# Last image of a fused norm, attention and residual kernel: first half's factors spread by TensorE instead of rows through DRAM

## The chip, the cores and the metric

One core of a Trainium2 chip runs the whole program. The metric is device time in microseconds (us), from the first to the last instruction with what the launch adds around them; the median of three runs stands for a kernel.

## What is computed

```python
x = x + _L0_conv_ref(_gn(x), accumulators)          # group norm, then a log-sum-exp product per position
x = x + _L1_conv_ref(_gn(x), ...)                   # group norm, then attention over the 1024 positions
# _L1_conv_ref, per image:
nf = x / max(||x||, 1e-12);  A = softmax(5 * (nf @ adj_w @ nf.T - max))
h = A @ (x @ affine_w.T + affine_b)
h = (h - mean(h)) / sqrt(var(h) + 1e-5) * ln_g + ln_b   # mean and variance over the 128 channels
h = where(h >= 0, h, 0.01 * h)
```

There are 32 images of 32 x 32 positions with 128 channels, all in float32.

## The kernel before

The images lie in SBUF as `X`, channels on the partitions and 1024 positions along a row. The first 240 us compute the first layer; then the attention runs image by image (`b` from 0 to 31), each in 16 units (`k`): two halves of 512 positions (`e`), each with eight blocks of 128 keys. In a unit TensorE makes one block of logits (three products, line 1206) and, four units behind (`LAG`), adds one block to the output (`attend`); ScalarE takes the exponential (`weights`, lines 602 and 603) into a ring of four slots `SL`, and VectorE splits it into two parts (lines 926, in the units of `CAST`, and 928), which `attend` waits for. Every engine's order is written out by hand: each `attention()` is a list of "in unit k do this", and semaphores hold the engines to one another.

The finished output of an image (`out_of`, the left half of a pair of rooms) has still to be normalised over its channels, which lie on the partitions, and that is done during the next two images. `moments` (line 1219) sums the output and its squares with TensorE; `deviation_roots` (ScalarE, 622 and 628) and `inverse_deviations` (VectorE, 936 to 944) make two rows of factors per image, 1/sigma and mean/sigma; `put_rq` (317) sends them to DRAM and `load_rq` (329, 330) brings each back spread over all 128 partitions; `scale_output` (GpSimd, 442 and 444) multiplies and subtracts; `affine` (ScalarE, 632) applies gain and bias; `leaky` (VectorE, 948); `add_residual` (GpSimd, 450) adds the image, and `store` (337) sends it out. One queue, SP's, issues all these DMAs in program order: for each `b` first `store(b - 2)`, then `put_rq(b - 1)` and `load_rq(b - 1)`.

In the last image (31) the order differs. The moments of image 30 are summed in unit 5, their roots stand in unit 6 on ScalarE and their inverses in unit 7 on VectorE. The first half of image 31 has rows of its own (`last_qms`), moments in unit 14, and goes through DRAM and GpSimd like the others. The second half is closed by `closing()`: TensorE spreads the mean and the mean square over the partitions at once (1334), ScalarE takes a logarithm and an exponential (658, 660), VectorE refines and applies them (984 to 995), ScalarE applies gain and bias (662), and VectorE finishes both halves (997 to 1008). SP stores the first half when 1008 is done, and behind it the second (363).

VectorE's order at the end, which the change rewrites most:

```python
leaky(B - 2)                                                   # 948
last_out = last_out - SL[1]                                    # 984
SL[0] = (SL[0] * -0.5) * last_y ; SL[0] = SL[0] * last_y       # 986, 989
last_y = (SL[0] + 1.5) * last_y ; last_sq = last_out * last_y  # 991, 995
# waits for ScalarE's 662, then
last_out = max(0.01 * last_out, last_out) ; xv += last_out     # 997, 1001
# waits for ScalarE's 632 on the first half, then
out_of(31) = max(0.01 * out, out) ; xv += out_of(31)           # 1004, 1008
```

Of the kernel before, what the change touches and what calls it, by code (L numbers as in the profile page):

```python
# [13 lines left out]
P = 128  # L14
# [50 lines left out]
def build(nc, x, acc, adj_w, aff_w, aff_b, ln_g, ln_b, out, norm_rows, factor_rows):  # L65
    ctx = ExitStack()
    with ctx:
# [144 lines left out]
        last_rq_loaded = sem("last_rq_loaded")  # L212
# [4 lines left out]
        residual_added = sem("residual_added")  # L217
        last_steps = sem("last_steps")
        last_spread = sem("last_spread")
        last_centred = sem("last_centred")  # L220
        last_added = sem("last_added")
# [18 lines left out]
        LAST = 7  # L240
        last_out, last_sq = [pairs[(B - 1) % 2][:, t, HW:2 * HW] for t in (0, 1)]
        last_y = SQ[:, HW:2 * HW]
# [22 lines left out]

        def means_of(b):
            return NU[:, :] if b < B - 1 else SQ[:, 0:HW]
# [20 lines left out]
        def _(sp):  # L288
# [26 lines left out]
            def put_rq(b):  # L315
                sp.wait_ge(q_steps, 4 * (b + 1))
                sp.dma_start(factor_rows[b, :, 0:width(b)].rearrange("t (q n) -> q t n", q=Q), rows_of(b)[0:P:32, :, :])\
                    .then_inc(q_kept, 16)

            def load_rq(b):  # L320
                sp.wait_ge(q_kept, 16 * (b + 1))
                if b == B - 1:
                    sp.wait_ge(nTl_ready, B)
                elif b:
# [3 lines left out]
                loaded = rq_loaded if b < B - 1 else last_rq_loaded  # L328
                sp.dma_start(fac_of(b), factor_rows[b, 1:2, 0:width(b)].broadcast_to([P, width(b)])).then_inc(loaded, 16)
                sp.dma_start(means_of(b), factor_rows[b, 0:1, 0:width(b)].broadcast_to([P, width(b)])).then_inc(loaded, 16)  # L330

            def store(b):
                if b < B - 1:
                    sp.wait_ge(residual_added, b + 1)
                else:
                    sp.wait_ge(last_added, 1)
                sp.dma_start(out[b, :, 0:width(b)], X[:, place(b), 0:width(b)]).then_inc(stored, 16)
# [4 lines left out]
            def attention():  # L342
# [3 lines left out]
                for b in range(-2, B + 2):  # L346
# [12 lines left out]
                    if b == B - 1:  # L359
# [26 lines left out]
        def _(pool):  # L386
# [50 lines left out]
            def scale_output(b):  # L437
                if b < B - 1:
                    pool.wait_ge(rq_loaded, 32 * (b + 1))
                else:  # L440
                    pool.wait_ge(last_rq_loaded, 32)
                pool.tensor_tensor(fac_of(b), out_of(b), fac_of(b), ALU.mult).then_inc(output_weighted, 1)  # L442
                pool.wait_ge(output_weighted, b + 1)
                pool.tensor_tensor(fac_of(b), fac_of(b), means_of(b), ALU.subtract).then_inc(output_centred, 1)
# [7 lines left out]
            def attention():  # L452
# [14 lines left out]
                scale_output(B - 1)  # L467
                add_residual(B - 2)

# [8 lines left out]
        def _(act):  # L478
# [171 lines left out]
            def closing():  # L650
# [5 lines left out]
                act.wait_ge(last_spread, 1)  # L656
# [4 lines left out]
                act.wait_ge(last_centred, 2)  # L661
                act.activation(last_out, last_sq, ACT.Identity, bias=lbc[:, :], scale=gcol[:, :]).then_inc(affine_done, 1)
                affine(B - 1)

            def attention():
                opening()
                for b in range(B):
                    for k in range(UN):
# [21 lines left out]
                        if k == (8 if b < B - 1 else 6) and b:  # L690
                            deviation_roots(b - 1)
# [43 lines left out]
        def _(dve):  # L735
# [245 lines left out]
            def closing():  # L981
                leaky(B - 2)
                dve.wait_ge(last_spread, 2)
                dve.tensor_tensor(last_out, last_out, SL[1], ALU.subtract).then_inc(last_centred, 1)
                dve.wait_ge(last_steps, 2)
                dve.scalar_tensor_tensor(out=SL[0], in0=SL[0], scalar=-0.5, in1=last_y, op0=ALU.mult, op1=ALU.mult)\
                    .then_inc(last_steps, 1)
                dve.wait_ge(last_steps, 3)
                dve.tensor_tensor(SL[0], SL[0], last_y, ALU.mult).then_inc(last_steps, 1)
                dve.wait_ge(last_steps, 4)  # L990
                dve.scalar_tensor_tensor(out=last_y, in0=SL[0], scalar=1.5, in1=last_y, op0=ALU.add, op1=ALU.mult)\
# [11 lines left out]
                dve.wait_ge(affine_done, B + 1)  # L1003
                dve.scalar_tensor_tensor(out=out_of(B - 1), in0=out_of(B - 1), scalar=SLOPE, in1=out_of(B - 1),
                                         op0=ALU.mult, op1=ALU.max).then_inc(leaky_done, 1)
                dve.wait_ge(leaky_done, B)
                xv = X[:, place(B - 1), half(0)]
                dve.tensor_tensor(xv, xv, out_of(B - 1), ALU.add).then_inc(last_added, 1)

            def attention():  # L1010
                opening()
                for b in range(B):
                    for k in range(UN):
# [32 lines left out]
                        if k == (10 if b < B - 1 else 7) and b:  # L1046
# [99 lines left out]
        def _(pe):  # L1146
# [179 lines left out]
            def closing():  # L1326
# [3 lines left out]
                n = 2 * B - 1  # L1330
                spread = Dm[:, 0:1].broadcast_to([P, P])
# [119 lines left out]
```

## Time and profile before

| | us |
|---|---|
| median of 3 runs | 1120.37 |
| lowest and highest run | 1118.96, 1120.86 |
| span of the profiled execution | 1118.2 |
| TensorE busy in it | 1034.9 (93%) |
| ScalarE busy | 911.4 (82%) |
| VectorE busy | 804.3 (72%) |
| GpSimd busy | 536.2 (48%) |

Of the profiled execution only the span is listed, from the first to the last instruction; the median lies 2.2 us above it, which holds what lies around the span and the difference from run to run. A busy share is an average over the span; the end of the span, after TensorE's last block, is read from the chain of waits and from the timelines.

### The profile page before, as it was taken

Reading aid. Unit: us, or ns where it says so; the run is one execution under the profiler, and the core shown is the slowest. Engines: PE = TensorE matmul, PEld = TensorE weight load, DVE = VectorE, ACT = ScalarE, POOL = GpSimd, SP = SyncE. Lnnn points to the kernel's source line nnn. Section 1 sums busy time; section 2 is a strip of 40 time slices with the busy share of each in tenths; the row PEclk is TensorE's granted clock in tenths of the full one; section 3 lists DMA queues with packets and bytes.
Section 4 is the critical chain, followed back from the end, with each engine's and each line's share of the span. In section 5 each row is a group of like instructions: output and inputs, shape, how many; then the busy total and the mean of one; then the engine's idle time right before and its main releaser. Section 6 shows DMA issues by size and latency. Waiting matters only on the chain.

```text
span 1118.2 us, 19802 instructions
## 1 busy us (share of the span) xinstructions
PE 1034.9 (93%) x7144; PEld 784.9 (70%) x7144; DVE 804.3 (72%) x1385; ACT 911.4 (82%) x1703; POOL 536.2 (48%) x267
## 2 busy tenths in 40 slices
PE   1199999968999999999999999999999999999994
PEld 0055555546887877777777777777777788777772
DVE  7723555578777777777777777777777777777776
ACT  1699999538888888888888888888888888888784
POOL 0044455503355555555555555555555555555543
PEclk9999999969999999999999999999999999999998
DMA  8989999730122222222322222223222222222213
GB/s 358 397 330 403 411 404 406 312 151 19 57 77 77 77 76 77 76 76 76 105 104 96 101 107 96 95 80 100 86 77 77 76 76 76 77 77 77 76 57 115
DMA packets 33421, 159.13 MB, mean 142 GB/s; under 512 B 4268, under 2 KB 4904, under 8 KB 23080
## 3 DMA queue, kind: packets, MB, share of 16 engines
q1 hardware_dynamic: 33320, 157.82, 37.1%
q8 instruction: 59, 0.97, 0.4%
q14 instruction: 42, 0.34, 0.1%
HBM read 136.97 MB, written 20.83 MB: 141 GB/s over the span
## 4 chain that ended last, share of the span: by engine, by line
PE 84%; DMA 7%; DVE 4%; ACT 1%; issue 1%; POOL 1%; SPq 1%; POOLq 0%; ACTq 0%; DVEq 0%
PE PS L1207 22%; PE PS L1208 21%; PE PS L1209 21%; PE PS L1225 5%; DMA Wt<-acc 4%; PE PS L1184 4%; PE PS L1174 4%; PE PS L1219 2%; PE PS L1195 2%; DMA X<-x 2%; DVE st L751 2%; PE PS L1213 2%; DMA NU<-factor_rows 0%; SPq L294 0%; PE PS L1240 0%
## 5 line engine op out<-in xcount | busy, mean ns | idle before, releaser
L928 DVE TENSOR_TENSOR Pl<-PS,Ph 128x512 fp32r<-128x512 f32 x512 | 348.1, 690 | 183.6 <-ACT PS L603 178.7
L602 ACT ACTIVATE Ph<-PS 128x512 fp32r<-128x512 f32 x384 | 235.0, 612 | 94.8 <-PE PS L1209 92.1
L603 ACT ACTIVATE PS<-PS 128x512 f32<-128x512 f32 x512 | 305.7, 611 | 7.9 <-PE PS L1209 7.9
L1207 PE MATMUL PS<-Ph,hh 128*128 128x512 f32 x512 | 206.4, 403 | 0.3 <-DVE Pl L928 0.3
L1208 PE MATMUL PS<-Pl,hh 128*128 128x512 f32 x512 | 200.0, 391 | 0.0
L1207 PE MATMUL PS<-uTh,nTh 128*128 128x512 f32 x512 | 199.9, 390 | 0.0
L1209 PE MATMUL PS<-uTh,nTl 128*128 128x512 f32 x512 | 199.6, 390 | 0.0
L1208 PE MATMUL PS<-uTl,nTh 128*128 128x512 f32 x512 | 199.6, 390 | 0.0
L1209 PE MATMUL PS<-Ph,hl 128*128 128x512 f32 x512 | 199.5, 390 | 0.0
L425 POOL TENSOR_TENSOR hl<-X,hh 128x1024 fp32r<-128x1024 f32 (+1 forms) x33 | 77.2, 2339 | 195.4 <-ACT hh L587 169.1
L408 POOL TENSOR_TENSOR LL<-LL 128x512 f32<-128x512 f32 x64 | 82.6, 1290 | 137.5 <-ACT LL L500 137.5
L1207 PEld LDWEIGHTS PS<-Ph,hh 128*128 128x128 f32 x512 | 96.2, 188 | 46.7 <-issue 25.9
L450 POOL TENSOR_TENSOR X<-X 128x1024 f32<-128x1024 f32 x31 | 74.4, 2400 | 102.0 <-DVE X L948 102.0
L850 DVE TENSOR_TENSOR X<-PS,X 128x512 f32<-128x512 f32 x64 | 44.3, 692 | 95.7 <-PE PS L1195 95.7
L1207 PEld LDWEIGHTS PS<-uTh,nTh 128*128 128x128 f32 x512 | 96.2, 188 | 20.8
L1209 PEld LDWEIGHTS PS<-Ph,hl 128*128 128x128 f32 x512 | 96.1, 188 | 20.5
L1209 PEld LDWEIGHTS PS<-uTh,nTl 128*128 128x128 f32 x512 | 96.1, 188 | 20.5
L1208 PEld LDWEIGHTS PS<-uTl,nTh 128*128 128x128 f32 x512 | 96.1, 188 | 20.3
L1208 PEld LDWEIGHTS PS<-Pl,hh 128*128 128x128 f32 x512 | 96.3, 188 | 17.5
L492 ACT ACTIVATE ET<-X,NB,RS 128x128 f32<-128x128 f32 x256 | 104.3, 483 | 1.7 <-DVE NB L820 1.7
L442 POOL TENSOR_TENSOR X<-X 128x1024 f32<-128x1024 f32 (+1 forms) x32 | 76.8, 2401 | 43.5 <-DMA NU<-factor_rows 42.1
L926 DVE CAST Ph<-PS 128x512 fp32r<-128x512 f32 x128 | 87.4, 683 | 3.0 <-ACT PS L603 3.0
(136 smaller groups left out, 1595.5 us busy)
## 6 DMA issues: line engine op xcount, KB each, us to landing
Wt<-acc SPq DMA_DIRECT2D x64, 1024.0 KB, 7.5
out<-X SPq DMA_DIRECT2D x38, 512.0 KB, 2.6
X<-x SPq DMA_DIRECT2D x16, 1024.0 KB, 19.7
SQ<-norm_rows SPq DMA_DIRECT2D x31, 512.0 KB, 3.7
X<-factor_rows SPq DMA_DIRECT2D x31, 512.0 KB, 4.1
NU<-factor_rows SPq DMA_DIRECT2D x31, 512.0 KB, 5.0
X<-out SPq DMA_DIRECT2D x7, 512.0 KB, 5.8
out<-X SPq DMA_DIRECT2D x2, 256.0 KB, 2.4
```

Of the source, the lines that this page charges most:

```text
L408: pool.tensor_tensor(LL[:, c % 2, 0, :], LL[:, c % 2, 0, :], LL[:, c % 2, 1, :], ALU.subtract)\
L425: return pool.tensor_tensor(hl_.rearrange("p t c -> p (t c)"), hf_, hh_.rearrange("p t c -> p (t c)").bitcast(F32), ALU.subtract)
L442: pool.tensor_tensor(fac_of(b), out_of(b), fac_of(b), ALU.mult).then_inc(output_weighted, 1)
L450: pool.tensor_tensor(xv, xv, out_of(b), ALU.add).then_inc(residual_added, 1)
L492: act.activation(ET[:, g % 2, b, :], X[:, b, g * GP:(g + 1) * GP], ACT.Exp, bias=NB[:, b:b + 1], scale=RS[:, b:b + 1]).then_inc(exps_ready, 1)
L602: act.activation(Ph[:, g % RING, :], sl, ACT.Exp, scale=SHARP)
L603: act.activation(sl, sl, ACT.Exp, scale=SHARP).then_inc(weights_ready, 1)
L926: dve.tensor_copy(Ph[:, r, :], SL[r]).then_inc(weights_cast, 1)
L928: dve.tensor_tensor(Pl[:, r, :], SL[r], Ph[:, r, :].bitcast(F32), ALU.subtract)\
L1207: pe.matmul(out_, lh, rh, start=start, stop=False)
L1208: pe.matmul(out_, lh, rl, start=False, stop=False)
L1209: return pe.matmul(out_, ll, rh, start=False, stop=stop)
```

## The change

For the first half of image 31 the factors no longer leave SBUF. TensorE spreads each of the two rows over the partitions: four products of 128 columns, whose stationary operand is one column of the identity repeated 128 times, into the ring's slots `SL[2]` (1/sigma) and `SL[3]` (mean/sigma). VectorE multiplies and subtracts, reading the slots in PSUM, where GpSimd had done so from SBUF. ScalarE squares the reciprocal root (`last_y2`), so that VectorE's three refining steps become two. Gain and bias of the second half go from ScalarE (662) to a VectorE tensor_scalar. GpSimd adds the first half's residual, VectorE the second's. The stores of the two halves wait for two semaphores. `put_rq`, `load_rq` and `scale_output` of image 31 are gone. Roots and inverses of image 30's moments move one unit forward, to units 5 and 6; their sums on TensorE stay in unit 5.

```diff
@@ SP
+            def store_last():
+                for e, added in ((0, first_added), (1, last_added)):
+                    sp.wait_ge(added, 1)
+                    sp.dma_start(out[B - 1, :, half(e)], X[:, place(B - 1), half(e)]).then_inc(stored, 16)
...
-                for b in range(-2, B + 2):
+                for b in range(-2, B + 1):
...
-                    if b == B - 1:
-                        put_rq(b)
-                        load_rq(b)
-                sp.wait_ge(last_steps, LAST)
-                sp.dma_start(out[B - 1, :, half(1)], X[:, place(B - 1), half(1)]).then_inc(stored, 16)
+                store_last()
@@ GpSimd
-                scale_output(B - 1)
                 add_residual(B - 2)
+
+                pool.wait_ge(first_leaky, 1)
+                xv = X[:, place(B - 1), half(0)]
+                pool.tensor_tensor(xv, xv, out_of(B - 1), ALU.add).then_inc(first_added, 1)
@@ ScalarE, closing
-                act.wait_ge(last_spread, 1)
+                act.wait_ge(last_spread, 2)
...
-                act.wait_ge(last_centred, 2)
-                act.activation(last_out, last_sq, ACT.Identity, bias=lbc[:, :], scale=gcol[:, :]).then_inc(affine_done, 1)
-                affine(B - 1)
+                act.wait_ge(last_steps, 2)
+                act.activation(last_y2, last_y, ACT.Square).then_inc(last_steps, 1)
+                act.wait_ge(first_centred, 1)
+                act.activation(out_of(B - 1), fac_of(B - 1), ACT.Identity, bias=lbc[:, :], scale=gcol[:, :])\
+                    .then_inc(affine_done, 1)
@@ ScalarE, attention
-                        if k == (8 if b < B - 1 else 6) and b:
+                        if k == (8 if b < B - 1 else 5) and b:
                             deviation_roots(b - 1)
@@ VectorE, closing
+                dve.wait_ge(last_spread, 1)
+                dve.tensor_tensor(fac_of(B - 1), out_of(B - 1), SL[2], ALU.mult).then_inc(first_weighted, 1)
                 leaky(B - 2)
-                dve.wait_ge(last_spread, 2)
+                dve.wait_ge(last_spread, 3)
                 dve.tensor_tensor(last_out, last_out, SL[1], ALU.subtract).then_inc(last_centred, 1)
-                dve.wait_ge(last_steps, 2)
-                dve.scalar_tensor_tensor(out=SL[0], in0=SL[0], scalar=-0.5, in1=last_y, op0=ALU.mult, op1=ALU.mult)\
+                dve.wait_ge(last_spread, 4)
+                dve.wait_ge(first_weighted, 1)
+                dve.tensor_tensor(fac_of(B - 1), fac_of(B - 1), SL[3], ALU.subtract).then_inc(first_centred, 1)
+
+                dve.wait_ge(last_steps, 3)
+                dve.scalar_tensor_tensor(out=SL[0], in0=SL[0], scalar=-0.5, in1=last_y2, op0=ALU.mult, op1=ALU.mult)\
                     .then_inc(last_steps, 1)
-                dve.wait_ge(last_steps, 3)
-                dve.tensor_tensor(SL[0], SL[0], last_y, ALU.mult).then_inc(last_steps, 1)
                 dve.wait_ge(last_steps, 4)
-                dve.scalar_tensor_tensor(out=last_y, in0=SL[0], scalar=1.5, in1=last_y, op0=ALU.add, op1=ALU.mult)\
+                dve.scalar_tensor_tensor(out=SL[0], in0=SL[0], scalar=1.5, in1=last_y, op0=ALU.add, op1=ALU.mult)\
                     .then_inc(last_steps, 1)
...
-                dve.tensor_tensor(last_sq, last_out, last_y, ALU.mult).then_inc(last_centred, 1)
+                dve.tensor_tensor(last_sq, last_out, SL[0], ALU.mult).then_inc(last_centred, 1)
                 dve.wait_ge(affine_done, B)
-                dve.scalar_tensor_tensor(out=last_out, in0=last_out, scalar=SLOPE, in1=last_out, op0=ALU.mult,
-                                         op1=ALU.max).then_inc(last_steps, 1)
-                dve.wait_ge(last_steps, 6)
+                dve.scalar_tensor_tensor(out=out_of(B - 1), in0=out_of(B - 1), scalar=SLOPE, in1=out_of(B - 1),
+                                         op0=ALU.mult, op1=ALU.max).then_inc(first_leaky, 1)
+                dve.wait_ge(last_centred, 2)
+                dve.tensor_scalar(last_out, last_sq, gcol[:, :], lbc[:, :], ALU.mult, ALU.add).then_inc(last_scaled, 1)
+                dve.wait_ge(last_scaled, 1)
+                dve.scalar_tensor_tensor(out=last_sq, in0=last_out, scalar=SLOPE, in1=last_out, op0=ALU.mult,
+                                         op1=ALU.max).then_inc(last_scaled, 1)
+                dve.wait_ge(last_scaled, 2)
                 xv = X[:, place(B - 1), half(1)]
-                dve.tensor_tensor(xv, xv, last_out, ALU.add).then_inc(last_steps, 1)
...
+                dve.tensor_tensor(xv, xv, last_sq, ALU.add).then_inc(last_added, 1)
@@ VectorE, attention
-                        if k == (10 if b < B - 1 else 7) and b:
+                        if k == (10 if b < B - 1 else 6) and b:
                             inverse_deviations(b - 1)
@@ TensorE, closing
+                def spread_first(t, w):
+                    for q in range(Q):
+                        last = pe.matmul(SL[w][:, q * QH:(q + 1) * QH], ident[:, 32 * q:32 * q + 1].broadcast_to([P, P]),
+                                         last_qms[:, t, :], start=True, stop=True)
+                    last.then_inc(last_spread, 1)
+
+                def spread_last(v, w):
+                    pe.wait_ge(output_taken, 4 * B - 1 + w)
+                    pe.matmul(SL[w], Dm[:, 0:1].broadcast_to([P, P]), v, start=True, stop=True).then_inc(last_spread, 1)
+
+                pe.wait_ge(q_steps, 4 * B)
+                spread_first(1, 2)
+                spread_last(last_sq, 0)
+                spread_last(last_out, 1)
+                spread_first(0, 3)
```

## Rows read from the trace of the kernel before

**Rows 1.** The page's first line: the span.

```profile
span 1118.2 us, 19802 instructions
```

**Rows 2.** Chain of waits, its last 28 us: start us, us, engine, tile, line.

```profile
1090.82 2.17 DMA factor_rows<-X
...
1103.38 1.25 ACT X L632
...
1104.65 1.23 DVE X L948
1105.88 0.60 DVE X L984
...
1107.12 0.71 DVE PS L989
...
1107.86 0.70 DVE SQ L991
...
1108.58 2.62 DVE X L995
...
1111.23 0.82 ACT X L662
...
1112.08 0.70 DVE X L997
...
1114.13 0.69 DVE X L1008
```

**Rows 3.** Timeline of GpSimd: start us, us, engine, line, operation, out<-in [idle before].

```profile
1087.82 2.40 POOL L450 TENSOR_TENSOR X<-X 128x1024 f32<-128x1024 f32 x1 [5.83 <-DVE X L948]
...
1104.69 2.32 POOL L442 TENSOR_TENSOR X<-X 128x512 f32<-128x512 f32 x1 [1.34 <-DMA SQ<-factor_rows]
...
1108.31 2.34 POOL L450 TENSOR_TENSOR X<-X 128x1024 f32<-128x1024 f32 x1
```

**Rows 4.** Timeline of SP's queue: start us, us of issuing, line, DMA.

```profile
1070.11 0.57 SPq L317 DMA_DIRECT2D factor_rows<-X  x1
1071.87 0.33 SPq L329 DMA_DIRECT2D X<-factor_rows  x1
...
1090.25 0.35 SPq L337 DMA_DIRECT2D out<-X  x1
...
1110.67 4.52 SPq L337 DMA_DIRECT2D out<-X  x2
1115.24 0.67 SPq L363 DMA_DIRECT2D out<-X  x1
```

**Rows 5.** Timeline of VectorE in units 6 and 7 of image 31.

```profile
1086.52 1.22 DVE L948 SCALAR_TENSOR_TENSOR X<-X 128x1024 f32<-128x1024 f32 x1
1087.66 0.69 DVE L926 CAST Ph<-PS 128x512 fp32r<-128x512 f32 x1
1088.38 0.69 DVE L928 TENSOR_TENSOR Pl<-PS,Ph 128x512 fp32r<-128x512 f32 x1
...
1090.37 0.42 DVE L944 TENSOR_TENSOR X<-PS,X 128x256 f32<-128x256 f32 x1
```

**Rows 6.** Timeline of TensorE: block 7's first product, and the two spreads.

```profile
1090.04 0.39 PE L1207 MATMUL PS<-Ph,hh 128*128 128x512 f32 x1
...
1101.59 1.98 PE L1334 MATMUL PS<-X,Dm 128*128 128x512 f32 x4 [0.69 <-ACT X L653]
```

**Rows 7.** Timeline of ScalarE: unit 6, and the output's last half.

```profile
1084.80 0.60 ACT L602 ACTIVATE Ph<-PS 128x512 fp32r<-128x512 f32 x1 [0.56 <-PE PS L1209]
...
1100.94 0.60 ACT L653 ACTIVATE X<-PS 128x512 f32<-128x512 f32 x1 [1.78 <-PE PS L1209]
```

**Rows 8.** Chain of waits: eight products of 128 columns, two instructions each.

```profile
1054.62 1.78 PE PS L1225 x16
```

**Rows 9.** Instructions of line 883: ns min/median/max, first and last start.

```profile
L883 DVE TENSOR_SCALAR X<-X,RS,NB x16: 803/805/808, 244.2 to 1047.5; 128x1024 f32<-128x1024 f32 x16
```

**Rows 10.** By windows: us, busy us PE, PEld, DVE, ACT, POOL, then granted clock.

```profile
1106.00:1108.00 2.00, 0.00 (x0) 0.00 (x0) 1.93 (x4) 0.00 (x0) 1.92 (x2) 1.00 0.04 8
```

More of the change, by code:

```diff
@@ L217, in build @@
         residual_added = sem("residual_added")
+        first_weighted = sem("first_weighted")
+        first_centred = sem("first_centred")
+        first_leaky = sem("first_leaky")
+        first_added = sem("first_added")
         last_steps = sem("last_steps")
@@ L220, in build @@
         last_centred = sem("last_centred")
+        last_scaled = sem("last_scaled")
         last_added = sem("last_added")
@@ L237, in norms_of @@
             return OO[0] if b == 1 else W0
-        LAST = 7
         last_out, last_sq = [pairs[(B - 1) % 2][:, t, HW:2 * HW] for t in (0, 1)]
-        last_y = SQ[:, HW:2 * HW]
+        last_y, last_y2 = SQ[:, HW:2 * HW], SQ[:, 0:HW]
         def half(e):
@@ L321, in load_rq @@
                 sp.wait_ge(q_kept, 16 * (b + 1))
-                if b == B - 1:
-                    sp.wait_ge(nTl_ready, B)
-                elif b:
+                if b:
                     sp.wait_ge(output_centred, b)
@@ L327, in load_rq @@
                     sp.wait_ge(stat_steps, 5 * NS)
-                loaded = rq_loaded if b < B - 1 else last_rq_loaded
-                sp.dma_start(fac_of(b), factor_rows[b, 1:2, 0:width(b)].broadcast_to([P, width(b)])).then_inc(loaded, 16)
-                sp.dma_start(means_of(b), factor_rows[b, 0:1, 0:width(b)].broadcast_to([P, width(b)])).then_inc(loaded, 16)
+                sp.dma_start(fac_of(b), factor_rows[b, 1:2, :].broadcast_to([P, NPOS])).then_inc(rq_loaded, 16)
+                sp.dma_start(NU[:, :], factor_rows[b, 0:1, :].broadcast_to([P, NPOS])).then_inc(rq_loaded, 16)
             def store(b):
[L333 to L337, printed above, removed]
+                sp.wait_ge(residual_added, b + 1)
+                sp.dma_start(out[b, :, :], X[:, place(b), :]).then_inc(stored, 16)
+            def store_last():
+                for e, added in ((0, first_added), (1, last_added)):
+                    sp.wait_ge(added, 1)
+                    sp.dma_start(out[B - 1, :, half(e)], X[:, place(B - 1), half(e)]).then_inc(stored, 16)
             def bring_back(i):
@@ L437, in scale_output @@
             def scale_output(b):
[L438 to L441, printed above, removed]
+                pool.wait_ge(rq_loaded, 32 * (b + 1))
                 pool.tensor_tensor(fac_of(b), out_of(b), fac_of(b), ALU.mult).then_inc(output_weighted, 1)
                 pool.wait_ge(output_weighted, b + 1)
-                pool.tensor_tensor(fac_of(b), fac_of(b), means_of(b), ALU.subtract).then_inc(output_centred, 1)
+                pool.tensor_tensor(fac_of(b), fac_of(b), NU[:, :], ALU.subtract).then_inc(output_centred, 1)
             def add_residual(b):
@@ L1328, in closing @@
                     attend(g)
-                n = 2 * B - 1
-                spread = Dm[:, 0:1].broadcast_to([P, P])
-                for w, v in ((0, last_sq), (1, last_out)):
-                    pe.wait_ge(output_taken, 2 * n + 1 + w)
-                    pe.matmul(SL[w], spread, v, start=True, stop=True).then_inc(last_spread, 1)
+                def spread_first(t, w):
[11 more added lines that the diff above has]
+                spread_first(0, 3)
             def attention():
```

12 lines of the change are left out of this document (1 added, 11 removed).

## Prediction

> **What bounds the kernel now.** I read the span first [rows 1], then the chain of waits over its last 28 us, then each engine's timeline over the same stretch. For most of the span the chain is TensorE's products, which the change does not touch. In the last image the chain leaves TensorE. It goes through VectorE's inverses of image 30's moments, SP's DMA of the factor row (issued 1090.82, landed 2.17 us later), the broadcast loads and GpSimd's scaling, then to ScalarE's affine of image 30 at 1103.38, VectorE's leaky until 1105.88, and from there along VectorE to 1114.82 [rows 2]. TensorE was done with the output by 1100.9, when ScalarE began to take it [rows 7]. So what counts is when affine(30) can start, VectorE's 8.94 us from 1105.88 to 1114.82, and the stores behind them. The reader should see in rows 2 that one entry of that stretch, L995, takes 2.62 us, where its like, L984, takes 0.60. GpSimd's L450 ran from 1108.31 to 1110.65 beside it [rows 3], and L995 ended 0.55 us after that. The mirror image is L442 on 512 columns: it began at 1104.69, beside L948 of VectorE, and took 2.32, ending 1.13 us after L948 did [rows 2, 3]. Both VectorE instructions read two operands in SBUF. Whichever started second waited for the first. VectorE's instructions that read one operand in PSUM show no such wait.
>
> **Image 30's factors, one unit earlier.** ScalarE's two root steps move from behind unit 6's exponentials into the 0.56 us that it sits idle before them [rows 7]; with their issue pitch they overrun it by about 0.07, an estimate from that row. VectorE's four inverse steps (1089.07, where L928 ends, to 1090.80, 1.73 us [rows 5]) move in front of unit 7's cast, so they end near 1089.5, 1.26 us earlier. This buys almost nothing, because put_rq(30) stands behind store(29) on SP's queue. That store waits for GpSimd's L450 on image 29 (1087.82 to 1090.22 [rows 3]), which follows the unmoved leaky(29), and is issued at 1090.25 for 0.35 us [rows 4]. The row was issued at 1090.82, so at most it goes to 1090.69 with the 0.07 of delay counted: a gain of 0.13. Nor is it sure that it lands earlier: this one took 2.17 us with the store in front of it, the one of image 29 took 1.76 (issued 1070.11, its reader at 1071.87) with none [rows 2, 4]. If it trails the store's data, it lands 0.07 later. Bounds -0.13 and +0.07; I take 0, as the 2.17 says that the store sets the landing. The Trainium skill ("DMA: Bandwidth & Descriptors", Queues, rings and completion order) says that an engine of the DMA consumes its ring in order, which would make it +0.07 rather than -0.13; the trace's 2.17 against 1.76 agrees.
>
> **Its price on TensorE.** With the four steps ahead of them, unit 7's cast and split (0.72 and 0.69 [rows 5]) follow leaky's end (1087.81) and the 1.73 us: the split ends near 1090.95, where block 7's product started at 1090.04 [rows 6]. TensorE stalls by about 0.9 us in unit 11, and its end moves from 1100.9 to 1101.8. What hides that: ScalarE then squares and copies the last half until 1102.9, and affine(30) starts only at 1103.38. Left over: 0.5 us. If the stall went past 1.4 us, each further microsecond would be paid in full.
>
> **Removed.** Image 31's row to DRAM, both loads, and GpSimd's two instructions (L442's 2.32 and one more). None is on the chain, but they hold GpSimd, so that L450 on image 30 starts only at 1108.31. Without them it starts when leaky(30) ends, 1105.95, and is done by 1108.35, next to VectorE instructions that read PSUM: the wait inside L995 goes (2.62 to 0.60). The refining step L989 (0.74 with its gap) goes, and the trip to ScalarE for gain and bias (L995's end to L997's start, 0.88) goes [rows 2].
>
> **Added on TensorE.** Two spreads of four products, 8 instructions each, at 1.78/16 = 0.111 us [rows 8]: 0.89 us each. The wait for the inverses of image 31 is met: those were done before block 15's split. The first spread ends near 1102.7, VectorE's product takes 0.69 and is over at 1103.4, ahead of leaky(30) at 1104.65. The spreads of the square and the output take 1.98 [rows 6], to 1104.5, and the fourth ends at 1105.4; VectorE wants it at 1106.48. So these cost nothing with 1.1 us of cover. ScalarE's added Square is the third of three instructions of 0.60 [rows 7] behind affine(30)'s end at 1104.63: 1106.43, ahead of its reader at 1107.08. The clock was still 1.00 in 1106 to 1108 [rows 10], 2.4 us after TensorE's last product, so nothing here runs at the lower level.
>
> **The end, step by step**, from leaky(30)'s end at 1105.88 [durations from rows 2]. Subtract the mean (like L984, 0.60): 1106.48. Subtract on the first half, PSUM (new, 0.60): 1107.08. First refining step (as long as from 1106.48 to L989's start, 0.64): 1107.72. Second (L991's 0.70, taken as L989's pitch 0.74): 1108.46. Product with the PSUM slot (0.60): 1109.06; ScalarE's affine of the first half (0.82, from 1107.18) is done by then. First leaky: 0.70, the next instruction starts after 0.61, at 1109.67. Tensor_scalar: half of L883's 0.805 and a little, 0.42 [rows 9]: 1110.09. GpSimd's add on the first half could start at 1109.83. No row shows a tensor_scalar beside GpSimd; if it does not hold GpSimd, the add is over near 1111.1, if it does, at 1110.09 + 1.13 = 1111.22 (L442's rest behind L948). Bounds 0 and 0.13; I take the 0.13, the nearest row being L442's. The Trainium skill ("SBUF — State Buffer", Who interferes with whom) says that a VectorE instruction in a two-port mode, tensor_scalar among them, locks GpSimd out as well; no run here shows it yet; by it the later end is right. Second leaky reads SBUF alone and is held by the add, ending 0.55 behind it (as L995 did): 1111.77. Residual add, 0.71: 1112.48. Against 1114.82 that is 2.34 us less.
>
> **The store.** Before, the second half's DMA was issued at 1115.24, 0.40 us behind the first half's, which waited for L1008 ahead of it in the queue [rows 4]. Now the first goes out near 1111.25 and the last at 1112.50: 2.74 us earlier; with the first one's data out of the way I take 0.1 off its landing (bounds 0 and 0.2). Sum: 2.34 + 0.40 + 0.1 = 2.84 us. Span 1118.2 to 1115.4; on the median, 1120.37 to 1117.5.
>
> **The rivals.** First, the order of the lock: if VectorE's second leaky and add both get through ahead of GpSimd, VectorE is done near 1111.5, but the first half's add ends about 1112.65 and the second store queues 0.4 behind the first: 1113.1 instead of 1112.5, hence 1118.1. For it: these instructions come 0.02 us apart. Against it: GpSimd's request is there 0.3 us before the second leaky. Chance 0.15. Second, TensorE's stall in units 7 to 11 runs on, because VectorE has no idle time to catch up: at 3 us instead of 0.9 it passes the cover by 1.6, giving 1119.1. Against it: the four steps are only moved, not added, and VectorE's work is caught up by unit 8. Chance 0.09. Third, on the slower side: the 0.9 us stall drops TensorE's clock to its lower level (1.2 for 2.4 GHz). What TensorE does from 1090.04 to the output's end at 1100.9, 10.9 us [rows 6, 7], would take twice that from 1090.95, to 1112.7; the square with its hand-over (0.65), the pair of spreads (twice 1.98) and the last one (twice 0.89) follow, and VectorE could subtract only near 1119.1 instead of 1106.48, so 12.6 - 2.84 later than before: 1130.1. It decides as soon as the stall is long enough for a drop; against it, an idle stretch of 0.69 [rows 6] and one of over 2 us [rows 10] leave the clock at 1.00. Chance 0.04. Fourth, the earlier factors do help and affine(30) starts 1.2 us sooner: 1116.3. Against it stands the store in front of them. Chance 0.07. My forecast gets 0.65.
>
> **How the numbers follow.** A measurement of this kernel can tell about 0.2%, 2.24 us, from no change: the lines are 1118.13 and 1122.61. The forecast's bounds (0.2 on the factors, 0.13 on the lock, 0.1 on the landing) and the spread of the runs shown (1.9 us between three, so some 0.7 on a median) leave about a tenth of its 0.65 above 1118.13. Faster: 0.58 of it, 0.07 of the fourth, about half of the first rival: 0.70. Same: the rest of these and the second: 0.25. Slower: 0.05, the third with a little for what I do not see. The range takes in the first, second and fourth rivals with half the spread of a median: 1116.0 to 1119.4.
>
> **What would show it.** Right: GpSimd's L450 on image 30 at about 1105.9, the product that stood at L995 at 0.6 to 0.7 us, second leaky stretched to about 1.5 us, put_rq(30) no more than 0.15 us earlier, a stall of TensorE near 1090, last store about 2.7 us earlier. Wrong: affine(30) starting later than 1103.5 (then TensorE's end or the DMA is at fault), VectorE waiting for the fourth spread, or a granted clock under 1.00 before 1104.

## The result and the profile after

The change makes the kernel faster: medians 1116.22 us against 1120.02 (six runs each), ratio 0.9968 with a 95% interval of 0.9953 to 0.9983. That is 3.6 us by the ratio, between 1.9 and 5.3; the forecast was 2.84. Two later measurements of the same kernel gave 0.9961 (0.9944 to 0.9977) and 0.9972 (0.9959 to 0.9985).

The span of the profiled execution after, from its page; its own time was 1118.71 us, the slowest of its six runs:

```profile
span 1117.0 us, 19831 instructions
```

Against [rows 1] that is only 1.2 us less, and the reason is ahead of the change. Up to unit 5 of image 31 every engine has the same instructions in both kernels, yet image 30's moments, the first piece below, start anywhere from 1081.1 to 1087.2 us in the fourteen profiles of this study; the three latest starts belong to three kernels that ran on one chip. Nearly all of this arises in the first 290 us: image 0's moments already start anywhere from 285.5 to 292.3 us, and from there to image 30's it takes 794.9 to 796.8 us in all fourteen. A few microseconds of each profile are not the change's. So profiles are compared here from that start on, in a stretch called **the last stage**: from the first of the eight instructions of image 30's moments (four products, L1218; 1082.17 before, 1084.04 after) to the end of the span. It lasts 36.03 us before and 32.96 after.

Chain of waits of the kernel after, start us, us, engine, tile, line; the lines that answer to [rows 2]:

```profile
1084.04 0.99 PE PS L1218 x8
...
1089.69 2.41 POOL X L442
...
1092.11 0.34 SPq L331
...
1092.50 2.42 DMA factor_rows<-X
...
1104.98 1.25 ACT X L627
...
1107.39 0.68 DVE X L983
1108.07 0.60 DVE X L986
1108.67 0.62 DVE PS L989
...
1109.31 0.71 DVE PS L992
...
1110.05 0.69 DVE X L996
1110.73 0.60 DVE X L998
1111.34 0.47 DVE X L1001
...
1111.83 1.64 DVE X L1003
...
1113.49 0.69 DVE X L1007
```

The product that stood at L995 and took 2.62 us [rows 2] is L996 and takes 0.69. ScalarE's trip for gain and bias is L1001 with 0.47. One entry stands out: L1003, the second half's leaky, with 1.64 us, where the first half's, L998, takes 0.60. And the row of image 30's factors now leaves directly behind the store L331, which waits for GpSimd's L442: the chain no longer passes through VectorE's inverses.

GpSimd's timeline after, beside [rows 3], and SP's, beside [rows 4]:

```profile
1107.56 2.35 POOL L442 TENSOR_TENSOR X<-X 128x1024 f32<-128x1024 f32 x1 [2.61 <-DVE X L945]
1111.42 1.50 POOL L463 TENSOR_TENSOR X<-X 128x512 f32<-128x512 f32 x1 [1.51 <-DVE X L998]
```

```profile
1109.94 0.35 SPq L331 DMA_DIRECT2D out<-X  x1
1112.94 1.62 SPq L336 DMA_DIRECT2D out<-X  x2
```

The last line merges the stores of the two halves; its 1.62 us run from the start of the first issue to the end of the second. VectorE's tensor_scalar, from its timeline (the chain above counts only the 0.47 us until the next instruction could go on):

```profile
1111.25 0.54 DVE L1001 TENSOR_SCALAR X<-X,gcol,lbc 128x512 f32<-128x512 f32 x1
```

GpSimd's residual of image 30 is done at 1109.91, before the product L996 starts. Its add on the first half (L463) runs from 1111.42 to 1112.92, and VectorE's L1003 ends at 1113.47. The first half's store is issued at 1112.94, the second half's when VectorE has ended at 1114.18.

TensorE's timeline after in unit 11, beside [rows 6], and ScalarE's at the last output, beside [rows 7]:

```profile
1092.72 0.50 PE L1206 MATMUL PS<-Ph,hh 128*128 128x512 f32 x1 [0.65 <-DVE Pl L925]
```

```profile
1104.05 0.59 ACT L649 ACTIVATE X<-PS 128x512 f32<-128x512 f32 x1
1104.98 1.24 ACT L627 ACTIVATE X<-X,lbc,gcol 128x1024 f32<-128x1024 f32 x1 [0.34 <-POOL X L436]
```

The stall is there, released by VectorE's split (L925), and affine(30), L627, still waits for GpSimd, by 0.34 us. The same two waits are 0.97 and 0.56 us in the second profile of this kernel (c_after), 0.67 and 0.36 in the third (c_after5).

The last stage in pieces, worked out from the chains of each kernel (start of the moments; issue of image 30's row; start of affine(30); end of leaky(30); end of VectorE; end of the span):

| us | before | before, again | after | after, again | after, third |
|---|---|---|---|---|---|
| moments to issue of the row | 8.65 | 8.65 | 8.46 | 8.79 | 8.49 |
| row to affine(30) | 12.56 | 12.25 | 12.48 | 12.71 | 12.45 |
| affine(30) to leaky(30)'s end | 2.50 | 2.50 | 2.50 | 2.50 | 2.51 |
| leaky(30)'s end to VectorE's end | 8.94 | 8.93 | 6.70 | 6.70 | 6.70 |
| VectorE's end to the span's end | 3.38 | 3.15 | 2.82 | 2.73 | 2.54 |
| last stage | 36.03 | 35.48 | 32.96 | 33.43 | 32.69 |

The means are 35.76 and 33.03: 2.73 us saved, 2.24 of it in VectorE's sequence and 0.57 at the stores; the first two rows give 0.07 and -0.14, less than they scatter. VectorE's sequence comes out alike to 0.01 us every time, so a single profile tells a tenth of a microsecond there, where the medians need a whole one. The experiments below have one profile each, so a sequence is compared to a tenth and a whole stage only to some 0.7 us.

### The profile page after: what moved, and what is told of

It is laid out like the page before. It is cut to its first block, busy times and chain, and to the rows that moved or that the text cites. A ratio compares the mean times of both kernels' runs of the same rounds, so it can differ in the third digit from the quotient of the medians.

```text
span 1117.0 us, 19831 instructions
## 1 busy us (share of the span) xinstructions
PE 1036.2 (93%) x7160; PEld 785.7 (70%) x7160; DVE 803.7 (72%) x1386; ACT 911.7 (82%) x1703; POOL 534.7 (48%) x266
## 4 chain that ended last, share of the span: by engine, by line
PE 82%; DMA 9%; DVE 4%; ACT 2%; issue 2%; POOL 1%; SPq 1%; POOLq 0%; ACTq 0%; DVEq 0%
PE PS L1206 22%; PE PS L1207 21%; PE PS L1208 21%; DMA Wt<-acc 6%; PE PS L1224 5%; PE PS L1183 4%; PE PS L1173 3%; PE PS L1218 2%; DMA X<-x 2%; PE PS L1194 2%; DVE st L748 2%; PE PS L1212 1%; DMA NU<-factor_rows 0%; SPq L294 0%; PE PS L1239 0%
## 5 line engine op out<-in xcount | busy, mean ns | idle before, releaser
L925 DVE TENSOR_TENSOR Pl<-PS,Ph 128x512 fp32r<-128x512 f32 x512 | 348.0, 690 | 183.9 <-ACT PS L598 179.1
L442 POOL TENSOR_TENSOR X<-X 128x1024 f32<-128x1024 f32 x31 | 74.5, 2402 | 105.2 <-DVE X L945 105.2
L434 POOL TENSOR_TENSOR X<-X 128x1024 f32<-128x1024 f32 x31 | 74.6, 2405 | 41.0 <-DMA NU<-factor_rows 41.0
```

The source lines that it names most:

```text
L442: pool.tensor_tensor(xv, xv, out_of(b), ALU.add).then_inc(residual_added, 1)
L925: dve.tensor_tensor(Pl[:, r, :], SL[r], Ph[:, r, :].bitcast(F32), ALU.subtract)\
```

## The experiments

**The same kernel once more, twice, and the kernel before.**

> The changed kernel once more. The stage that the change touches, from the start of image 30's moments (the eight products of unit 5) to the end of the span, was 36.03 us before and 32.96 after. If that length belongs to the program and the rest of the medians' 3.80 us is difference from run to run, it comes again within 0.2 us (32.8 to 33.2), and the ratio is 0.9973, give or take 0.0015. If the change also made something ahead of that stage faster, the ratio stays at 0.9966 or lower and the stage's share of it is short by some 0.7 us.

> The changed kernel again, beside the two that follow. The instructions up to unit 5 of the last image are the same in all of these kernels, so the start of image 30's moments differs from run to run only by chance (1081.1 to 1084.2 us so far, ten profiles); the stage from there lasts 32.9 to 33.5 us (32.96 and 33.43 so far), leaky(30)'s end to VectorE's end 6.70 us. The ratio should lie between 0.9955 and 0.9980.

> The kernel before, once more, against itself. It tells how far the last stage of one and the same kernel differs from profile to profile: the stage from the start of image 30's moments to the end of the span was 36.03 us, leaky(30)'s end to VectorE's end 8.94, VectorE's end to the end of the span 3.38. If the stage is a property of the program, it comes again between 35.7 and 36.4, and the ratio is 1.000 within its interval. If single profiles scatter by a microsecond or more in it, the 3.07 us read from one pair of profiles is worth little.

They gave stages of 33.43, 32.69 and 35.48 us, in the table above, ratios of 0.9961, 0.9972 and, for before against itself, 1.0002 (0.9984 to 1.0021). The two stages of the changed kernel missed their narrow ranges by 0.2 us and so did before's; a whole stage scatters by some 0.7 us, through the broadcast loads and the end. The mean of the stage's gain (2.73 us) lies inside all three intervals of the ratio, towards their small end. The medians' surplus of about 1 us is not seen in the images ahead of the stage: from image 0's moments to image 30's it takes 795.2 and 795.4 us in the two profiles before and 795.5, 794.9 and 795.2 in the three after. What is left is the stretch up to image 0's moments, whose starts scatter by nearly 7 us; whether the surplus is all chance, these runs do not settle.

**Roots and inverses back in units 6 and 7.** This undoes the second part of the change alone.

```diff
-                        if k == (8 if b < B - 1 else 5) and b:
+                        if k == (8 if b < B - 1 else 6) and b:
                             deviation_roots(b - 1)
-                        if k == (10 if b < B - 1 else 6) and b:
+                        if k == (10 if b < B - 1 else 7) and b:
                             inverse_deviations(b - 1)
```

> The changed kernel with roots and inverses of image 30 back in units 6 and 7. Theory (SP's queue sets the row's issue, and the stall has cover): TensorE's stall in unit 11 (0.65 us idle) goes and its end comes 0.7 us earlier, but affine(30) waits for GpSimd anyway, which starts 0 to 0.3 us later; the stage of 32.96 us becomes 33.0 to 33.3. Rival (the earlier factors help by their full 1.3 us): 34.2. Rival (the stall costs its length): 32.2.

Stage 33.33 us, ratio 0.9973 (0.9959 to 0.9986). The row is issued 8.65 us after the moments, and affine(30) starts 12.54 later: within the scatter of the changed kernel. TensorE's first spread starts 18.55 us after the moments (at 1101.22) instead of 19.31 (at 1103.35), so the stall is gone, and nothing ends sooner. The move to units 5 and 6 neither gains nor costs beyond that scatter; both rivals fall.

**Image 30's row ahead of image 29's store.** In SP's program, `store(29)` moves behind `put_rq(30)` and `load_rq(30)`:

```diff
-                    if b >= 2:
+                    if 2 <= b < B - 1 or b == B:
                         store(b - 2)
...
                         put_rq(b - 1)
                         load_rq(b - 1)
+                    if b == B - 1:
+                        store(b - 2)
```

> The changed kernel with the DMAs of image 30's factors ahead of image 29's store on SP's queue. Theory: the row is issued as the inverses end, 1.1 us earlier, and lands 1.76 us after issue instead of 2.42, so GpSimd is done 1.8 us earlier; then affine(30) waits for ScalarE's copy of the last half, which TensorE's end sets, and starts only 0.34 us earlier; the stage becomes 32.6. Rival (the row's landing is not set by the store): unchanged, 32.96. Rival (TensorE's end and ScalarE's copy do not bind): 31.2.

Stage 32.51 us, 0.5 less than the changed kernel's mean; ratio 0.9959 (0.9945 to 0.9973). SP's queue in this kernel:

```profile
1089.22 0.56 SPq L317 DMA_DIRECT2D factor_rows<-X  x1
1090.96 0.33 SPq L326 DMA_DIRECT2D X<-factor_rows  x1
1091.33 0.43 SPq L327 DMA_DIRECT2D NU<-factor_rows  x1
1091.81 15.84 SPq L331 DMA_DIRECT2D out<-X  x2
```

The last line merges two stores; image 29's is the one issued at 1091.81. The row now leaves 7.33 us after the moments (8.46 to 8.79 in the changed kernel). Its reader L326 starts 1.74 us after the row's issue, against 2.42 to 2.44 with the store in front. So the store held the row both ahead of its issue and on its way. What was not foreseen is that the broadcast load L327 behind it becomes slower, 5.7 us instead of 4.7 to 5.0 in the changed kernel's profiles. Here the store is issued 0.5 us behind the load; that this slows it is not shown by one profile. And the gain ends where it was forecast to end; the chain leaves GpSimd for TensorE and ScalarE:

```profile
1101.10 0.24 PE PS L1210
...
1101.37 0.60 ACT X L650
1101.96 0.06 ACT X L651
...
1102.34 1.25 ACT X L629
```

affine(30), L629, now stands behind ScalarE's square and copy of the last output (L650, L651), which TensorE's last block released.

**A longer stall on TensorE.** Behind image 30's inverses in unit 6, VectorE makes five copies that nobody reads:

```diff
                             inverse_deviations(b - 1)
+                            if b == B - 1:
+                                for o in (ZB[:, half(0)], ZB[:, half(1)]):
+                                    dve.tensor_copy(o, W0)
+                                for o in (n2x, n2a, n2y):
+                                    dve.tensor_copy(o[:, :], W0[:, 0:QR])
```

> The changed kernel with five copies from PSUM added on VectorE behind image 30's inverses in unit 6, some 2.3 us of work that nobody reads. Theory: TensorE's stall grows from 0.7 to 3.0 us, its cover (0.34 us between ScalarE's copy and affine(30)) is used up, and about 1.95 us show: stage 34.9. Rival (there is more cover, or VectorE catches up): 33.0 to 33.5. Rival (a stall of this length drops TensorE's clock to its lower level): over 41.

Stage 36.29 us, 3.3 more than the changed kernel's and 1.4 more than the theory's 34.9; ratio to before 1.0002 (0.999 to 1.0014): the whole gain is gone. TensorE waited 2.83 us for unit 7's split, against 0.76 in the mean of the changed kernel's three profiles:

```profile
1093.48 0.50 PE L1211 MATMUL PS<-Ph,hh 128*128 128x512 f32 x1 [2.83 <-DVE Pl L925]
```

But the first spread starts 3.7 us later (23.13 us after the moments; 19.42 in that mean), 1.6 more than the stall grew. By windows, us, busy us of PE, PEld, DVE, ACT and POOL, then TensorE's granted clock:

```profile
1093.00:1094.00 1.00, 0.52 (x2) 0.47 (x3) 1.00 (x3) 0.00 (x0) 0.00 (x0) 1.00 0.00 0
1094.00:1095.00 1.00, 1.00 (x4) 0.81 (x4) 1.00 (x3) 0.00 (x0) 0.00 (x0) 0.64 0.41 115
1095.00:1096.00 1.00, 1.00 (x4) 0.71 (x4) 0.22 (x1) 0.20 (x1) 0.00 (x0) 0.50 1.15 291
1096.00:1097.00 1.00, 1.00 (x4) 0.81 (x3) 0.58 (x1) 1.00 (x3) 0.00 (x0) 0.50 0.88 307
1097.00:1098.00 1.00, 1.00 (x5) 0.76 (x4) 0.80 (x2) 0.38 (x1) 0.00 (x0) 0.65 0.79 324
1098.00:1099.00 1.00, 1.00 (x6) 0.82 (x5) 0.00 (x0) 0.86 (x2) 0.29 (x1) 1.00 0.03 12
```

The granted clock fell to 0.50, the lower of its two levels (1.2 GHz), shortly after TensorE had taken up work again, and came back to 1.00 about 3.5 us later while it was busy. From 1094.29 to 1097.70, eight products lie 0.43 us apart instead of 0.23: 8 x 0.20 is 1.6 us, which is what the theory lacked. So the cover is as small as forecast (3.7 us later at TensorE, 3.3 at the end: 0.4), the rival of more cover falls, and the clock rival is right that a stall can drop the clock and wrong on its price, because the clock rises again. The changed kernel's stalls of 0.65, 0.97 and 0.67 us left it at 1.00 in every window from 1088 to 1104.

**The product through PSUM, alone, in the kernel before.** The last refining step writes to the PSUM slot instead of SBUF:

```diff
-                dve.scalar_tensor_tensor(out=last_y, in0=SL[0], scalar=1.5, in1=last_y, op0=ALU.add, op1=ALU.mult)\
+                dve.scalar_tensor_tensor(out=SL[0], in0=SL[0], scalar=1.5, in1=last_y, op0=ALU.add, op1=ALU.mult)\
                     .then_inc(last_steps, 1)
...
-                dve.tensor_tensor(last_sq, last_out, last_y, ALU.mult).then_inc(last_centred, 1)
+                dve.tensor_tensor(last_sq, last_out, SL[0], ALU.mult).then_inc(last_centred, 1)
```

> The kernel before with one thing changed: the last refining step writes to the PSUM slot, so that the product that stood at L995 reads one operand in SBUF and one in PSUM. Theory (its 2.62 us were a wait for GpSimd's L450, because both read SBUF): the product takes 0.7 us, ScalarE's affine follows, and the next wait is VectorE's first leaky, which reads SBUF alone and is held until L450 ends; of the 1.93 us about 1.6 are left, stage 34.4 instead of 36.03. Rival (the wait was for the data or for ScalarE): unchanged, 36.0.

Stage 34.11 us. The medians (1119.49 against 1120.85, ratio 0.9983, 0.9961 to 1.0005) cannot tell it from none, the sequence can: leaky(30)'s end to VectorE's end took 7.37 us instead of 8.94, 1.57 less, where 1.6 was expected. Its chain:

```profile
1110.42 0.70 DVE X L995
...
1111.14 0.82 ACT X L662
...
1111.99 1.06 DVE X L997
```

and GpSimd's residual of image 30 in it:

```profile
1110.14 2.35 POOL L450 TENSOR_TENSOR X<-X 128x1024 f32<-128x1024 f32 x1
```

L995 starts 0.28 us after L450 and now does not wait; L997, which reads SBUF alone, does, until 0.56 us after L450's end at 1112.49. The 2.62 us were a wait for GpSimd.

**The spread alone, in the kernel before.** The first part of the change without the rest: TensorE spreads the first half's factors, VectorE multiplies and subtracts, `put_rq`, `load_rq` and `scale_output` of image 31 are left out; refining steps, gain and bias on ScalarE, residuals and stores are those of before. The first product stands ahead of leaky(30), the subtraction behind that of the second half.

```diff
-                scale_output(B - 1)
...
-                        put_rq(b)
-                        load_rq(b)
...
+                pe.wait_ge(q_steps, 4 * B)
+                spread_first(1, 2)
+                spread_first(0, 3)
...
+                dve.wait_ge(first_spread31, 1)
+                dve.tensor_tensor(fac_of(B - 1), out_of(B - 1), SL[2], ALU.mult).then_inc(first_weighted, 1)
...
+                dve.wait_ge(first_spread31, 2)
+                dve.wait_ge(first_weighted, 1)
+                dve.tensor_tensor(fac_of(B - 1), fac_of(B - 1), SL[3], ALU.subtract).then_inc(output_centred, 1)
```

> The kernel before with the first half's factors spread by TensorE and scaled on VectorE, GpSimd's scaling and image 31's DMAs gone; the second half, its gain and bias on ScalarE, the residuals on VectorE and the units of image 30's factors stay as before. Theory: GpSimd's L450 starts as leaky(30) ends, so the product at L995, which still reads SBUF alone, finds it done and takes 0.7 us; VectorE pays 0.6 us for the subtraction; stage 34.7, 1.3 us less than before. Rival (the gain of the change is that the rows no longer pass through DRAM, on the path that ends last): 33.5 or less. Rival (the lock is no matter): 36.6.

Stage 34.27 us, ratio 0.9991 (0.9971 to 1.0012), again not to be told from none by the medians; VectorE's sequence 7.61 us, 1.33 less than before where 1.3 was expected. Its product still reads two operands in SBUF and takes 0.70:

```profile
1109.95 0.70 DVE X L998
```

because GpSimd, without the first half to scale, is done in time:

```profile
1106.73 2.35 POOL L449 TENSOR_TENSOR X<-X 128x1024 f32<-128x1024 f32 x1 [2.61 <-DVE X L946]
```

So the two ways of taking the same wait away, with the rows through DRAM kept or gone, give 1.57 and 1.33 us. The DRAM path itself was not on the path that ends last; what counted was that the work behind it kept GpSimd busy until its residual met VectorE's product. The 0.24 between the two is what is left of the added subtraction (0.60) against the rest of the wait for L450 (0.36, as L997 still lost it above).

**The first half's residual on VectorE.**

```diff
-                pool.wait_ge(first_leaky, 1)
-                xv = X[:, place(B - 1), half(0)]
-                pool.tensor_tensor(xv, xv, out_of(B - 1), ALU.add).then_inc(first_added, 1)
...
                 dve.tensor_scalar(last_out, last_sq, gcol[:, :], lbc[:, :], ALU.mult, ALU.add).then_inc(last_scaled, 1)
+                dve.wait_ge(first_leaky, 1)
+                xv = X[:, place(B - 1), half(0)]
+                dve.tensor_tensor(xv, xv, out_of(B - 1), ALU.add).then_inc(first_added, 1)
```

> The changed kernel with the first half's residual added by VectorE instead of GpSimd. Theory: the second leaky, 1.63 us beside GpSimd's add, takes 0.7; the add costs VectorE 0.6; 0.4 us are left over, stage 32.55. Rival (nothing is held, the second leaky waited for its input): stage 33.6, the add's 0.6 on top.

Sequence 6.24 us instead of 6.70, stage 32.70, ratio 0.9973 (0.9948 to 0.9998). Chain, with the add at L1000 and the second leaky at L1002:

```profile
1111.48 0.46 DVE X L997
1111.94 0.60 DVE X L1000
1112.53 0.61 DVE X L1002
```

The leaky goes from 1.64 to 0.61, the add costs 0.60. The rest of its 1.64 was the wait for GpSimd, and an engine taken in to help cost 0.46 us more than doing the work on VectorE.

**The tensor_scalar from PSUM.**

```diff
-                dve.tensor_tensor(last_sq, last_out, SL[0], ALU.mult).then_inc(last_centred, 1)
+                dve.tensor_tensor(SL[1], last_out, SL[0], ALU.mult).then_inc(last_centred, 1)
...
-                dve.tensor_scalar(last_out, last_sq, gcol[:, :], lbc[:, :], ALU.mult, ALU.add).then_inc(last_scaled, 1)
+                dve.tensor_scalar(last_out, SL[1], gcol[:, :], lbc[:, :], ALU.mult, ALU.add).then_inc(last_scaled, 1)
```

> The changed kernel with the product of the second half written to PSUM, so that the tensor_scalar reads PSUM. Theory (a tensor_scalar from SBUF to SBUF holds GpSimd out): GpSimd's add takes 1.27 us instead of 1.50 though it starts beside the tensor_scalar, which itself takes 0.6 to 0.7 instead of 0.54; the second leaky ends 0.2 us earlier, stage 32.75. Rival (the 1.50 has another cause): the add still takes 1.50, stage 32.96 or a little more.

Sequence 6.46 us, stage 32.60, ratio 0.9956 (0.9938 to 0.9975). VectorE's tensor_scalar and GpSimd's add in this kernel:

```profile
1108.47 0.80 DVE L1001 TENSOR_SCALAR X<-PS,gcol,lbc 128x512 f32<-128x512 f32 x1
```

```profile
1108.63 1.26 POOL L463 TENSOR_TENSOR X<-X 128x512 f32<-128x512 f32 x1 [1.51 <-DVE X L998]
```

The add ran beside it unhindered, 1.26 us instead of 1.50, and the tensor_scalar itself took 0.80 instead of 0.54 (0.6 to 0.7 was expected): slower, but in the shadow of the add. In these profiles a tensor_scalar from SBUF does hold GpSimd out, one from PSUM does not.

**What beats the changed kernel.** First the inverses of image 30 in VectorE's unit 5, on top of the row ahead of the store:

```diff
-                        if k == (10 if b < B - 1 else 6) and b:
+                        if k == (10 if b < B - 1 else 5) and b:
                             inverse_deviations(b - 1)
```

> The changed kernel with the DMAs of image 30's factors ahead of the store, as in e4_row_ahead, and the four inverse steps one unit further ahead, in unit 5 of VectorE, where it sat idle for about a microsecond. Theory: TensorE's stall in unit 11 goes (block 7's split is ready just in time), the row leaves about 4.5 us earlier, and affine(30) waits for ScalarE's copy alone, 1.1 us earlier than in the changed kernel: stage 31.9. Rival (the stall only moves to unit 10, because unit 6's split is late): 32.5, as in e4_row_ahead.

Stage 31.47 us, ratio 0.9953 (0.9936 to 0.9969). TensorE's timeline shows no idle time from 1092 to 1106 any more; the row leaves 4.67 us after the moments, and affine(30), L629, follows ScalarE's copy directly:

```profile
1106.30 0.59 ACT X L651
1106.89 1.14 ACT X L629
```

Then, on top of that, image 30 out of the way before TensorE ends, and the residual on VectorE as above:

```diff
                 # ScalarE, closing
+                affine(B - 2)
                 act.wait_ge(attended, UN * B)
                 act.activation(last_sq, OO[1], ACT.Square).then_inc(output_taken, 1)
                 act.activation(last_out, OO[1], ACT.Copy).then_inc(output_taken, 1)
-                affine(B - 2)
                 # VectorE, closing
+                leaky(B - 2)
                 dve.wait_ge(last_spread, 1)
                 dve.tensor_tensor(fac_of(B - 1), out_of(B - 1), SL[2], ALU.mult).then_inc(first_weighted, 1)
-                leaky(B - 2)
```

> e9_inverses_unit5 with three more moves: affine(30) on ScalarE ahead of the wait for the last block, leaky(30) on VectorE ahead of the first half's product, and the first half's residual on VectorE (as in e5_add_on_dve). Theory: GpSimd is done with image 30 before TensorE ends, so the end now hangs on TensorE's last spread: VectorE subtracts on the first half about 1.65 us earlier than in the changed kernel, and the add gives 0.46 more: stage 31.0, about 2 us less than the changed kernel, ratio near 0.994. Rival (GpSimd is later than that, and affine(30) then delays the taking of the last output): stage 33 or more.

Stage 30.71 us, 2.3 less than the changed kernel and 5.0 less than before; ratio 0.995 (0.9933 to 0.9967), beside 0.9972 for the changed kernel on the same chip. The two intervals overlap, and against e9_inverses_unit5 the medians even stand the other way round (1115.52 to 1114.86). What tells these three apart is the stage, with one profile each for the last two: VectorE ends 27.9 us after the moments here, 28.8 in e9_inverses_unit5 and 30.1 to 30.7 in the changed kernel. The chain now runs on TensorE to its very end:

```profile
1104.93 0.89 PE PS L1332 x8
1105.83 1.78 PE PS L1338 x4
1107.60 0.91 PE PS L1332 x8
...
1108.53 0.69 DVE X L984
```

VectorE's subtraction L984 waits for the fourth spread; the DMAs and GpSimd are off the path.

## Why the prediction was right

**The bound was read rightly; the time has luck in it.** The last stage gave 2.73 us in the mean of the profiles (forecast 2.84), the ratio 3.6 us; the time, 1116.22, lies in the range, 1.3 us below the point and 0.2 above its lower end. The point was set on the median of three runs, 1120.37; six gave 1120.02. The time stands where the fourth rival had put it (1116.3, affine(30) 1.2 us sooner), but that rival did not occur: affine(30) started 20.9, 21.5 and 20.9 us after the moments, against 21.2 and 20.9 before. So the mechanism is borne out by the stage, and that the median fell a further microsecond below the point is not shown to be its doing.

**Image 30's factors, zero: right.** The row was issued 0.19 us earlier or 0.14 later than before in the three profiles, and landed 2.40 to 2.42 us after issue instead of 2.17: it trails the store. It landed 0.06, 0.37 and 0.08 us later than before, counted from the moments: nearer to the bound of +0.07 than to -0.13, and the 0.37 outside of both. In that profile, c_after, the row was issued late behind the store, so affine(30) too started 0.3 us later than before, which the prediction had named as a sign of being wrong; the sequence behind it was unchanged. e1_roots_back gave the other side, no loss when undone, and e4_row_ahead named the store as the cause. The rule of the Trainium skill ("DMA: Bandwidth & Descriptors", Queues, rings and completion order) that the prediction set beside this step agrees: the row's reader started 2.44 us after its issue behind the store, 1.74 ahead of it.

**The stall on TensorE: right.** Forecast 0.9 us at its end; TensorE sat idle for 0.65, 0.97 and 0.67 us, and the last output was taken 0.7, 1.1 and 0.7 us later than before, counted from the moments. The cover left over was forecast at 0.5; between the end of ScalarE's copy and affine(30) it is 0.34, 0.56 and 0.36, and 0.4 by e7_stall.

**TensorE's spreads and ScalarE's Square: free, as forecast.** In the first profile the fourth spread ended at 1107.07 and VectorE took it at 1107.99 (cover 0.9 us, forecast 1.1); the Square ended at 1108.02, its reader L989 started at 1108.59 (0.6, forecast 0.65).

**VectorE's sequence: 2.24 instead of 2.34.** Forecast 6.60 us from leaky(30)'s end, measured 6.70. Up to the start of the tensor_scalar the steps agree: it began 3.77 us behind leaky(30)'s end (1111.25 against 1107.48) where the sum gave 3.79. The mis-sized term is the tensor_scalar itself: half of L883 and a little was taken, 0.42 us, and it took 0.54, so that all behind it, held by it, came 0.1 later. Halving was the mistake: 0.805 us on 1024 columns and 0.54 on 512 leave 0.27 for 512 columns and as much again that did not shrink with them.

**The lock's order: right.** The tensor_scalar held GpSimd: the add took 1.50 us and ended 1.13 after the tensor_scalar did, the second leaky 0.55 after that. The 0.13 chosen inside its bounds was the right end, and the rule of the Trainium skill ("SBUF — State Buffer", Who interferes with whom) agrees: 1.50 us from SBUF against 1.26 from PSUM. The first rival, VectorE getting ahead of GpSimd, did not occur in any of the three profiles.

**The stores: 0.57 instead of 0.50**, within the bounds of the landing (0.6 at most), with a scatter of 0.3 from profile to profile.

**The rivals.** The running-on stall did not occur. The clock rival did not occur in the changed kernel, and e7_stall showed that its mechanism exists with another price: some 1.6 us, not 12.6, because the drop is not kept. The argument against it, that idle stretches had left the clock at 1.00 [rows 6, 10], was weaker than it looked: in the second profile of the same kernel (c_before) the stretch of [rows 10] has 0.82 instead of 1.00, and in e7_stall the clock read 1.00 through the idle stretch and fell after it. That nothing ran at the lower level is shown by the changed kernel's own windows. The fourth rival's condition was the store in front; with that taken away (e4_row_ahead) it gave 0.5 us of its 1.2, TensorE's end being the next bound, which the prediction had named as the cover of the stall but not as the limit of this rival.

## What to carry to other kernels

Look at what runs beside a step that takes several times as long as its like: here two engines waited for one another's access to SBUF, and a PSUM operand (1.57 us), a shorter job on the other engine (1.33) or no job there at all (0.46) each took the wait away. An earlier input is worth nothing while the queue that carries it waits for something else; read the queue's program order before pricing the move. When a change touches a few microseconds at the end, compare that stretch of the profiles from a common mark: VectorE's part of it repeated to 0.01 us and the whole stage to 0.7, where the runs differ by several.

## What the runs showed of the hardware that was not expected

In e7_stall a stall of 2.83 us on TensorE was followed by a granted clock of 0.50 only after work had resumed, and the clock rose again while TensorE was busy: the cost was the products issued meanwhile, 8 x 0.20 us. At the end of the kernel before, where no work resumed, the clock fell while TensorE was idle (1.00 in 1107 to 1108, 0.51 in 1108 to 1109). A tensor_scalar on 128x512 took 0.54 us from SBUF and 0.80 from PSUM, and the slower one gave the shorter end. In e4_row_ahead a broadcast load with a store issued 0.5 us behind it took 5.7 us instead of 4.7 to 5.0, so moving a small DMA ahead of a large one may have handed part of the wait on to the next; no run tests that alone.
